# q's rotary products summed on Pool before one turn, and a new order of an attention tile

**Profile.** The page is one execution under the profiler, slowest core; times in us unless marked ns, Lnnn a source line. Parts: engine busy times, 40 slices in busy tenths (PEclk is TensorE's granted clock), DMA queues, the critical chain, the costliest instruction groups (busy, mean ns, idle before and its releaser), DMA issues. The chain is left out here.

```text
span 1672.5 us, 32897 instructions
## 1 busy us (share of the span) xinstructions
PE 1503.3 (90%) x10332; PEld 928.0 (55%) x10332; DVE 1229.3 (74%) x2727; ACT 879.1 (53%) x2103; POOL 882.4 (53%) x939
## 2 busy tenths in 40 slices
PE   3489999999979779999999979899999978898985
PEld 1256666666644346666666654365555556675754
DVE  4578888888856468889888865556667685777754
ACT  1467777777742257777777752323333433343433
POOL 3468887888831168878888741124324443333410
PEclk9799999999989899999999989979999999999998
DMA  4010110111010001101110023000000000000001
GB/s 132 6 30 21 23 28 16 28 28 28 20 56 0 20 20 26 27 16 28 28 28 19 23 71 95 0 0 1 0 0 1 0 1 1 1 2 0 0 1 51
DMA packets 35683, 36.60 MB, mean 22 GB/s; under 512 B 6207, under 2 KB 25750, under 8 KB 35606
## 3 DMA queue, kind: packets, MB, share of 16 engines
q1 hardware_dynamic: 35606, 35.64, 8.4%
HBM read 14.66 MB, written 2.10 MB: 10 GB/s over the span
## 5 line engine op out<-in xcount | busy, mean ns | idle before, releaser
L986 ACT ACTIVATE scratch<-bank,big,scratch 128x128 f32<-128x128 f32 x512 | 229.1, 459 | 70.4 <-DVE big L1300 70.4
L711 POOL TENSOR_TENSOR scratch<-scratch,pow_half 128x8 f32<-128x8 f32 x128 | 212.1, 1657 | 10.8 <-POOL scratch L707 0.3
L738 POOL TENSOR_TENSOR big<-big 128x512 f32 (+1 forms) x128 | 163.1, 1274 | 24.2 <-DVE big L1318 13.1
L1775 PE MATMUL bank<-scratch 128*128 128x512 f32 x256 | 133.9, 627 | 26.1 <-DMA scratch<-big 16.9
L1148 ACT ACTIVATE scratch<-bank,scratch 128x512 f32<-128x512 f32 x128 | 82.0, 684 | 139.3 <-PE bank L2145 117.8
L1311 DVE TENSOR_TENSOR_SCAN big<-big,bank 128x512 f32<-128x512 f32 x128 | 152.9, 1195 | 2.3
L2145 PEld LDWEIGHTS bank<-scratch 128*128 128x128 f32 x1024 | 124.3, 194 | 28.2 <-issue 24.4
L1675 DVE SCALAR_TENSOR_TENSOR rot_raw<-bank,scratch,rot_raw 128x128 f32<-128x128 f32 x256 | 71.4, 341 | 91.2 <-PE bank L2145 91.1
L1841 PE MATMUL bank<-big,scratch 128*128 (+1 forms) x256 | 131.9, 597 | 0.0
L1892 PE MATMUL bank<-big,scratch 128*128 (+1 forms) x256 | 131.3, 595 | 0.3 <-DVE big L1318 0.3
L2136 PE MATMUL bank<-scratch 128*128 128x512 f32 x256 | 126.3, 628 | 3.6 <-ACT scratch L1148 2.2
(11 more groups left out here) (253 smaller groups left out, 3337.6 us busy)
## 6 DMA issues: line engine op xcount, KB each, us to landing
scratch<-scratch SPq DMA_DIRECT2D x112, 128.0 KB, 2.3
big<-in_L_attn_x SPq DMA_DIRECT2D x16, 256.0 KB, 4.4
scratch<-in_L_attn_W SPq DMA_DIRECT2D x4, 512.0 KB
scratch<-big SPq DMA_DIRECT2D x16, 128.0 KB, 2.3
out<-scratch SPq DMA_DIRECT2D x4, 512.0 KB, 3.2
scratch<-big SPq DMA_DIRECT2D x16, 127.8 KB, 2.3
scratch<-in_L_ffn_wqkv SPq DMA_DIRECT2D x2, 768.0 KB
scratch<-in_L_attn_h_w SPq DMA_DIRECT2D x4, 256.0 KB
```

Of the source, the lines that this page charges most:

```text
L711: pool.tensor_tensor(rnorm[:, m % 2, h8], sumsq_c[:, h8], pow_half[:, 0:HEADS], ALU.pow).then_inc(rnorm_done.sem, 1)
L738: pool.tensor_tensor(batch(y_all, b), batch(y_all, b), ch[:, s % 2], ALU.add).then_inc(y_added.sem, 1)
L986: ins = act.activation(probs[:, eo, r], bank[4 + eo][:, r * KEYS:(r + 1) * KEYS], ACT.Exp, scale=rnorm[:, m % 2, HEADS + h:HEADS + h + 1], ...
L1775: pe.matmul(bank[w][:, :], hpad[:, WIN + t * P:WIN + (t + 1) * P], wqkv[:, w], start=True, stop=True).then_inc(proj_filled.sem, 1)
```

**Timings so far.**

- median of 3 runs: 1672.29 us (1669.83 to 1676.05)
- the profiled execution's own time: 1674.26 us
- its span: 1672.5 us
- TensorE busy in the span: 1503.3 us (90%)
- VectorE: 1229.3 us (74%)
- ScalarE: 879.1 us (53%)
- Pool: 882.4 us (53%)
- mean granted clock of TensorE: 0.958

**Computes.**

```python
qkv = shift_token(x) @ wqkv
q, k, v = to_heads(...)                 # 8 heads of 64
q, k = l2norm(q) * qs, l2norm(k) * ksc
q = q * cos * scale + rotate_half(q) * sin * scale
k = k * cos / scale + rotate_half(k) * sin / scale
sim = einsum(q * 8, k of this window of 64 and the one before)   # masked
x = x + (softmax(sim) @ v) @ wo
# the scan: 16 states a channel
h = Abar_t * h + B_t * u_t ;  y_t = sum(C_t * h)
```

**Modification.** q's two rotary arrays are added on Pool, and TensorE turns the sum with four identity products in place of eight. q is turned at the beginning of the tile whose scores need it, and the projections of k and q of the next tile stand apart in TensorE's order, so that their squares, and the sums of squares, are made apart too. The additions to y are made a tile later. The orders of all engines within a tile are rewritten to fit. Cut to the core:

```diff
+                def sum_q(it, m):
+                    pool.wait_ge(q_rotary_parts.sem, q_rotary_parts.at(it, m + 1))
+                    pool.tensor_tensor(rot_q[:, 0], rot_q[:, 0], rot_q[:, 1], ALU.add).then_inc(q_rotated.sem, 1)
                 it0 = pool.snap(l * NB)
                 rsqrt(it0, 0, 0)
                 rotate_k(it0, 0)
+                sum_q(it0, 0)
                 rsqrt(it0, 0, 1)
                 meet(pool, "pool", l * 3 + 3)
+                def add_y(it, b, s):
+                    pool.wait_ge(scan_ch_done.sem, scan_ch_done.at(it, s + 1))
+                    wait_alone(pool, y_added.sem, y_added.at(it, s))
+                    pool.tensor_tensor(batch(y_all, b), batch(y_all, b), ch[:, s % 2], ALU.add).then_inc(y_added.sem, 1)
...
+                        of = b if m else b - 1
+                        if ahead:
                             rsqrt(it, m + 1, 0)
+                        if behind:
+                            add_y(it, of, 2 * m - 2)
+                        if ahead:
                             rotate_k(it, m + 1)
+                        if behind:
+                            add_y(it, of, 2 * m - 1)
+                        if ahead:
+                            sum_q(it, m + 1)
                             rsqrt(it, m + 1, 1)
-                        add_y(2 * m)
-                        add_y(2 * m + 1)
...
+                add_y(it_last, NB - 1, 2 * MT - 2)
+                add_y(it_last, NB - 1, 2 * MT - 1)
...
-                        copy_k(m)
-                        decay(it, b, 2 * m)
+                        if ahead:
+                            square(it, m + 1, 0)
+                        if behind:
+                            copy_probs(it, ring, 1)
                         copy_q(m)
-                        if behind:
-                            copy_probs(it, [ring[0] - 1], 1)
                         if ahead:
-                            square(it, m + 1)
+                            from_turn_bank(it, ring, vals[:, (m + 1) % MT], bank[2][:, :])
                         decay(it, b, 2 * m + 1)
+                        if ahead:
+                            decay(it, b, 2 * m + 2)
                         softmax(m, 0, (0, 1, 2, 3))
                         if ahead:
-                            from_turn_bank(it, ring, vals[:, (m + 1) % MT], bank[2][:, :])
+                            square(it, m + 1, 1)
                         if behind:
                             copy_oT(it, ring, m - 1)
                         softmax(m, 1, (0, 1))
+                        if ahead:
+                            copy_k(it, m + 1)
                         copy_probs(it, ring, 0)
                         softmax(m, 1, (2, 3))
-                        ring[0] += 1
...
+                    dve.wait_ge(squares_done.sem, squares_done.at(it, 2 * m + 2))
...
+                            sum_squares(it, m + 1, 0)
                         scan_in(2 * m)
+                        scan(2 * m)
                         if m >= 2 or prev:
                             residual(it, b, m - 2)
-                        if behind:
-                            invert_sums(it, m - 1)
-                        scan(2 * m)
-                        if ahead:
-                            sum_squares(it, m + 1)
-                        maxima(m, 0)
                         if ahead:
                             norm_k(it, m + 1)
                         if behind:
+                            invert_sums(it, m - 1)
+                        maxima(m, 0)
+                        scan_out(2 * m)
+                        if behind:
                             normalise(it, m - 1)
-                        scan_out(2 * m)
                         maxima(m, 1)
                         scan_in(2 * m + 1)
-                        scan(2 * m + 1)
                         if ahead:
                             rotate_q(it, m + 1)
+                            sum_squares(it, m + 1, 1)
+                        scan(2 * m + 1)
                         scan_out(2 * m + 1)
...
-                    done = (q_rotary_parts, k_rotated)[w]
+                    t, done = ((rot_q, q_rotated), (rot_k, k_rotated))[w]
                     pe.wait_ge(done.sem, done.at(it, m + 1))
                     for r in range(PAIRS):
-                        if w:
-                            ins = pe.transpose(bank[1][:, r * P:(r + 1) * P], rot_k[:, 0, r * P:(r + 1) * P], ident[:])
-                        else:
-                            for part in range(2):
-                                ins = pe.matmul(bank[0][:, r * P:(r + 1) * P], rot_q[:, part, r * P:(r + 1) * P], ident[:],
-                                                start=(part == 0), stop=(part == 1), is_transpose=True)
+                        ins = pe.transpose(bank[w][:, r * P:(r + 1) * P], t[:, 0, r * P:(r + 1) * P], ident[:])
                     ins.then_inc(qkT_filled.sem, 1)
...
-                scan_b(it0, 0, 0)
-                turn_qk(it0, 0, 0)
...
                             project(it, m + 1, 1)
-                            project(it, m + 1, 0)
+                        turn_qk(it, m, 0)
+                        if behind:
+                            copied[1] = turn_probs(it, ring, m - 1, 1)
+                        scan_b(it, b, 2 * m)
+                        scan_c(2 * m)
+                        if ahead:
+                            values(it, ring, (m + 1) % MT)
                         scores(m)
                         if behind:
                             weigh(it, copied[0], m - 1, 0)
                             weigh(it, copied[1], m - 1, 1)
                         if ahead:
-                            values(it, ring, (m + 1) % MT)
-                        scan_c(2 * m)
+                            project(it, m + 1, 0)
                         scan_b(it, b, 2 * m + 1)
                         if behind:
                             o_turned = turn_o(it, ring, m - 1)
                         scan_c(2 * m + 1)
+                        if ahead:
+                            turn_qk(it, m + 1, 1)
                         copied[0] = turn_probs(it, ring, m, 0)
                         if behind:
                             out_projection(it, o_turned, m - 1)
-                        if ahead:
-                            turn_qk(it, m + 1, 1)
-                            scan_b(it, b, 2 * m + 2)
-                        copied[1] = turn_probs(it, ring, m, 1)
-                        if ahead:
-                            turn_qk(it, m + 1, 0)
```

More of the change, by code:

```diff
@@ L369, in build @@
         q_rotary_parts = count("q_rotary_parts", TU)
+        q_rotated = count("q_rotated", TU)
         k_rotary_parts = count("k_rotary_parts", TU, True)
@@ L730, in _ @@
                 rotate_k(it0, 0)
+                sum_q(it0, 0)
                 rsqrt(it0, 0, 1)
                 meet(pool, "pool", l * 3 + 3)
+                def add_y(it, b, s):
+                    pool.wait_ge(scan_ch_done.sem, scan_ch_done.at(it, s + 1))
+                    wait_alone(pool, y_added.sem, y_added.at(it, s))
+                    pool.tensor_tensor(batch(y_all, b), batch(y_all, b), ch[:, s % 2], ALU.add).then_inc(y_added.sem, 1)
                 def turn(b, it, prev, nxt):
[L735 to L738, removed]
                     for m in range(MT):
-                        if m + 1 < MT or nxt:
+                        behind = m or prev
+                        ahead = m + 1 < MT or nxt
+                        of = b if m else b - 1
+                        if ahead:
                             rsqrt(it, m + 1, 0)
+                        if behind:
+                            add_y(it, of, 2 * m - 2)
+                        if ahead:
                             rotate_k(it, m + 1)
+                        if behind:
+                            add_y(it, of, 2 * m - 1)
+                        if ahead:
+                            sum_q(it, m + 1)
                             rsqrt(it, m + 1, 1)
-                        add_y(2 * m)
-                        add_y(2 * m + 1)
                 turn(0, it0, False, True)
@@ L928, in _, with square, copy_k @@
             with act.Fori(0, LAYERS) as l:
[L929 to L934, removed]
+                def square(it, m, w):
+                    n = 2 * m + w
+                    act.wait_ge(proj_filled.sem, proj_filled.at(it, n + 1))
+                    act.wait_ge(sumsq_done.sem, sumsq_done.at(it, n - 1))
+                    act.activation(squares[:, w], bank[1 - w][:, :], ACT.Square).then_inc(squares_done.sem, 1)
+                def copy_k(it, m):
+                    act.wait_ge(qkT_filled.sem, qkT_filled.at(it, 2 * m + 1))
+                    kb = bank[1][:, :].rearrange("p (r a t) -> p r a t", a=2, t=WIN)
+                    t = m % MT
+                    act.activation(kT.rearrange("p r (a t) -> p r a t", a=2)[:, :, :, t * WIN:(t + 1) * WIN], kb, ACT.Copy).then_inc(kT_copied.sem, 1)
```

(21 more changed lines are left out.)

**Forecast.** Pool, as tight as TensorE, was expected to set the pace at about 11.95 us a tile: 0.27 us less in each of 64 tiles, 17 us in all, giving 1655 us, range 1639 to 1678 us.

**After the run.** The kernel now needs 0.58% more time.

The changed kernel is slower: 1683.25 us (1680.3 to 1687.9, 8 runs) against 1675.21 us (1669.83 to 1676.87, 8 runs) before, a ratio of 1.0058 with a 95% interval of 1.0041 to 1.0076. The forecast was 1655 us, and its range ended at 1678.

The account below looks back on a forecast made before the run.

Parts of the forecast that it names:

- TensorE bounds the stage before: Attention stage of the kernel before: TensorE is the limit, busy in all of 100 us, with tiles of 12.22 us.
- Halving q's turn takes 0.43 us of a tile from TensorE: q's turn on TensorE: eight identity products take 0.87 us, four should take 0.43 us.
- Without another limit the tile is 11.8 us: Attention tile: if nothing else bound, it falls to about 11.8 us and the kernel by 28 us, to 1644 us.
- Pool sets the pace, at about 11.95 us: Attention tile after the change: Pool limits it at about 11.95 us, 0.27 us less a tile.
- the forecast's sum of 11.2 us: Pool's work in an attention tile: 9.9 us plus one more addition of 1.27 us makes 11.2 us.
- gaps of half a microsecond or more: Pool's gaps between dependent instructions in an attention tile, bringing its need to 11.7 to 12.0 us.
- VectorE's 10.9 us a tile stays: VectorE in the attention stage: its 10.9 us a tile is unchanged by the new order.
- The other side: Slower by over 0.5%, chance 0.14; strongest way: Pool's k rotation loop makes TensorE wait, 12.5 us a tile, 1690 us.
- k's loop: Pool's k rotation, turn, ScalarE copy, next key projection, square, sum, pow: misses its turn by half a microsecond a tile.
- The y additions and the next tokens have room: Attention stage: y additions a tile later have room; the next batch's token copy, with a shorter lead, still arrives in time.

**Why the prediction was wrong.**

The main cause of the loss: the changed order puts a small VectorE product, the softmax's bias, twice in each tile under a Pool instruction that it has to wait out, and the sum that moved to Pool puts that wait on the loop that sets the tile. With the product's second input moved from SBUF to PSUM (and the bias set to 0) the changed kernel took 1639.37 us, 44 us less than the 1683.25 us measured; the same edit in the kernel before gave 1675.42 us against 1676.34 us, no difference. Both parts are needed: with the new order but q's sum left on TensorE the kernel took 1669.35 us with the wait and 1663.40 us without it.

- *TensorE bounds the stage before.* Right. It was busy in all of the 100 us looked at (200 to 300 us of the span), in tiles of 12.24 us.
- *Halving q's turn takes 0.43 us of a tile from TensorE.* Right. With the product's second input in PSUM, so that it waits for nothing, the new order takes 12.03 us a tile with eight identity products and 11.59 us with four and Pool's sum, 0.44 us less.
- *Without another limit the tile is 11.8 us.* Slightly too long: 11.59 us. The forecast gave the new order itself nothing, but with q turned in eight as before it already takes 1669.35 us (0.995 of before, 0.9929 to 0.997), and 12.03 us a tile in place of 12.24 us where the product doesn't wait. Part of it shows in the rows: the key and query projections stood side by side before, 1.96 us from the first (250.10) to the scores' mask (252.06); apart they take 0.86 and 0.96 us. The rest of the 0.21 us was not followed.
- *Pool sets the pace, at about 11.95 us.* Wrong. Without the wait Pool kept up in tiles of 11.59 us, 95.81 us busy of 100. That is 11.1 us of work in a tile, close to the forecast's sum of 11.2 us, and less than 0.5 us of gaps. The forecast added gaps of half a microsecond or more without a row for them, and no run shows that Pool needs them. What mattered of Pool was the latency of one sum, 1.27 us between q's rotation and its turn, not a full engine.
- *VectorE's 10.9 us a tile stays.* This is the step that failed, and it turned the sign. VectorE's 10.9 us were carried over from the order before as if they couldn't change, and the loop through Pool's new sum was not added up. VectorE's list of instructions is the same, but its busy time rose to 95.72 us of 100, or 11.8 us a tile, because the bias product went from a median of 163 to 650 ns, twice a tile. Before, the maxima of the even heads came ahead of k's normalisation; the product then met Pool's pow and took 0.16 us, and the one of the odd heads met the last moments of the third product of Pool's rotation of k (rows of the kernel before, below). In the new order k's normalisation stands ahead of the maxima. It releases Pool's rotation, and the product comes 1.5 us after that normalisation began, in the middle of the rotation's first product; the one of the odd heads comes in the middle of the rotation's sum.

```profile
253.12 1.66 POOL L711 TENSOR_TENSOR scratch<-scratch,pow_half 128x8 f32<-128x8 f32 x1
...
254.24 0.16 DVE L1300 SCALAR_TENSOR_TENSOR big<-big,scratch 128x4 f32<-128x4 f32 x1
...
254.90 0.69 DVE L1243 TENSOR_TENSOR scratch<-bank,scratch 128x512 f32<-128x512 f32 x1 [0.50 <-POOL scratch L711]
...
257.32 0.64 POOL L723 TENSOR_TENSOR scratch<-scratch 128x256 f32<-128x256 f32 x1
...
257.82 0.16 DVE L1300 SCALAR_TENSOR_TENSOR big<-big,scratch 128x4 f32<-128x4 f32 x1
```

- *Why half a microsecond twice could cost more than the whole gain.* q's turn, the scan's product on TensorE, VectorE's course up to q's rotation, Pool's sum and q's next turn follow one another with hardly a gap: 12.36 us in one tile of the trace, about 1.0 us of it the waiting of the two products. With q's sum left on TensorE the products are about as long (median 635 ns), but TensorE has no gap and the wait costs some 6 us, hardly clear of the scatter, in place of 44: the loop is then no longer than TensorE's work.
- *The other side.* A loss was given a chance of 0.14 and was told as k's loop (rotation, turn, copy, next projection, pow) missing its turn, at 1690 us. The measured time came near that by another way: TensorE's own gaps in the 100 us, 2.7 us in 8 waits, are all for q's sum.
- *The y additions and the next tokens have room.* Nothing here contradicts it: where the product doesn't wait, the tile of 11.59 us has both where the change put them, and TensorE has no gap.

The bias product is the only VectorE instruction in the tile's loop that reads two tensors from SBUF (columns that serve as scalars aside); the others have an input in PSUM or read one tensor. The Trainium skill, in SBUF — State Buffer, section Who interferes with whom, says that a VectorE instruction with two SBUF inputs contends with an instruction of Pool (GpSimd there) that reads SBUF. The Trainium skill says in the same page, section Summary: rules for kernel authors, that the second of the two to issue is blocked until the first finishes. The trace of the changed kernel agrees where Pool's instruction has 128x512 elements, 122 products, or 128x256, one product: these 123 of 128 end with it, and with one input in PSUM none of 128 takes over 160 ns. It does not for the pow of 128x8: in the kernel before, 62 products began and ended inside Pool's 1.66 us pow and took 0.16 to 0.17 us, and there the measurement decides.

**What to carry over.**

When work is moved to Pool, or an order is changed against Pool's, list VectorE's instructions that read two SBUF tensors and see which Pool instruction each will land under: a 4-column product can last as long as a 512-column one. If it has to be there, an input in PSUM frees it, as measured here with a bias of 0; a kernel that keeps its bias would need q's inverse norm in PSUM, and neither that nor placing the product behind Pool's instruction was tried. Busy time that rises with an unchanged list of instructions can be waiting in another dress; and before an engine's sum is put between two stages, add up the loop that it closes, not only the engines' totals.

**What the hardware showed.**

- The bias product's wait is counted inside its duration, not in front of it: the median rose from 163 to 650 ns, with no idle time before it in the rows. The list of waits of 100 us of the changed kernel's first attention stage has no row in which VectorE waits for Pool.
- Which Pool instruction runs decides: under the pow of 128x8 (1.66 us) the product of 128x4 took 0.16 to 0.17 us, 62 times in the kernel before; under an addition or a product of 128x512 it lasted until that instruction's end, 122 times in the changed kernel. Why the pow doesn't hold it up is open.
- The memory of one input decides too: the same instruction with its second input in PSUM took 157 to 160 ns under the same Pool instructions.
